# Output stage of a graph network in the turned layout, with the block sums scaled at the convolution's eviction

### What does this kernel compute?

```python
def _L1_gnn_ref(feature, src, dst, W_self, W_inter):
    ...
    h = feature * (out_deg ** (-0.5))[:, None]
    h_self = jax.ops.segment_sum(h[src], dst, num_segments=n)
    m_inter = h[src] * feature[dst]
    h_inter = jax.ops.segment_sum(m_inter, dst, num_segments=n)
    rst = h_self @ W_self + h_inter @ W_inter
    rst = rst * (in_deg ** (-0.5))[:, None]
    rst = rst + feature @ W_self
    return rst
h = jnp.maximum(_layernorm(x, axis=-1), 0.0)
x = x + _L1_gnn_ref(h, src, dst, L1_gnn_W_self, L1_gnn_W_inter)
```

### What was edited?

The eviction of a block in the convolution is cut into two activations of 128 columns, each with a column of `in_deg` as scale, so that `sums` holds scaled rows. The output stage loads them straight into `hs`. TensorE turns h and hs; ScalarE evicts only the turned h; VectorE forms product and sum from the turned hs in PSUM and the turned h in SBUF; GpSimd has no work. The matmuls of a group now run behind the turns of the group two later instead of one later, and VectorE's result two behind `combine`, after it in order.

```diff
--- before.py
+++ after.py
@@ -1736,12 +1736,16 @@
                         act.wait_ge(stored[a], 16 * (s // (AR // 2)))
                     act.wait_ge(grouped, act.snap(final[b % 16] & (2 * TILES - 1)))
                     act.sem_inc(held, 1)
-                    act.activation(acc[:, b % AR, :], banks[:, b % BR, 0:WIDE], ACT.Copy).then_inc(acc_ready, 1)
+                    rows = P if s < NG else NR
+                    for c in range(2):
+                        last = act.activation(acc[0:rows, b % AR, c * P:(c + 1) * P],
+                                              banks[0:rows, b % BR, c * P:(c + 1) * P], ACT.Copy,
+                                              scale=k["in_deg"][0:rows, 2 * b + c:2 * b + c + 1])
+                    last.then_inc(acc_ready, 1)
                     act.wait_ge(acc_ready, b + 1)
                     act.activation(banks[:, b % BR, 0:WIDE], zeros[:, :], ACT.Copy).then_inc(banks_clear, 1)
                     if b % 2:
-                        rows, to = ((P, k["sums"][s * 512:s * 512 + 512, :]) if s < NG
-                                    else (NR, k["sums"][P * NT:N, :]))
+                        to = k["sums"][s * 512:s * 512 + 512, :] if s < NG else k["sums"][P * NT:N, :]
                         act.dma_start(to.rearrange("(p t) d -> p (t d)", p=rows),
                                       acc[0:rows, 2 * a:2 * a + 2, :].rearrange("p a n -> p (a n)"))\
                             .then_inc(stored[a], 16)
@@ -1778,23 +1782,20 @@
 
         R = RING
         x2 = sb("x2", [P, R, 4, D])
-        total = sb("total", [P, R, 4, D])
         hs = sb("hs", [P, R, 4, D])
         h = sb("h", [P, R, 4, D])
-        plus = total
-        times = sb("times", [P, R, 4, D])
-        bothT = sb("bothT", [P, R, 2, 512])
+        hT = sb("hT", [P, R, 512])
+        plusT = sb("plusT", [P, R, 512])
+        timesT = sb("timesT", [P, R, 512])
         res = sb("res", [P, R, 4, D])
         x_landed = [sem(f"x_landed{i}") for i in range(R)]
-        sums_landed = [sem(f"sums_landed{i}") for i in range(R)]
+        hs_landed = [sem(f"hs_landed{i}") for i in range(R)]
         stored = [sem(f"stored{i}") for i in range(R)]
-        h_ready, hs_ready, plus_ready, times_ready = (
-            sem("h_ready"), sem("hs_ready"), sem("plus_ready"), sem("times_ready"))
-        plus_turned, times_turned, plusT_ready, timesT_ready, product_ready, res_ready, held = (
-            sem("plus_turned"), sem("times_turned"), sem("plusT_ready"), sem("timesT_ready"),
-            sem("product_ready"), sem("res_ready"), sem("held"))
+        h_ready, hs_turned, h_turned, hT_ready, plus_ready, times_ready, product_ready, res_ready, held = (
+            sem("h_ready"), sem("hs_turned"), sem("h_turned"), sem("hT_ready"), sem("plus_ready"),
+            sem("times_ready"), sem("product_ready"), sem("res_ready"), sem("held"))
         dve_held = sem("dve_held")
-        bank_plus, bank_times, bank_out = k["bank"][0:2], k["bank"][2:4], k["bank"][4:6]
+        bank_hs, bank_h, bank_out = k["bank"][0:2], k["bank"][2:4], k["bank"][4:6]
 
         with nc.Block() as block:
             @block.sync
@@ -1802,11 +1803,9 @@
                 def load(s):
                     free = s.ago(R)
                     if s.had(R):
-
-                        sp.wait_ge(plus_turned, free)
-                        sp.wait_ge(times_ready, free)
-                    sp.dma_start(total[0:s.rows, s.slot, 0:s.tiles, :], node_rows(k["sums"], s))\
-                        .then_inc(sums_landed[s.slot], 16)
+                        sp.wait_ge(hs_turned, free)
+                    sp.dma_start(hs[0:s.rows, s.slot, 0:s.tiles, :], node_rows(k["sums"], s))\
+                        .then_inc(hs_landed[s.slot], 16)
                     if s.kept:
                         return
                     if s.had(R):
@@ -1822,27 +1821,14 @@
                 walk(sp, NG, RING, [(0, load), (5, store)], NODE_SIZES, KEPT)
                 wait_stored(sp, stored)
 
-            @block.gpsimd
-            def _(pool):
-                def add_rows(s):
-                    r, n = s.rows, s.tiles
-                    pool.wait_ge(hs_ready, s.done)
-                    pool.wait_ge(h_ready, s.done)
-                    pool.tensor_tensor(plus[0:r, s.slot, 0:n, :], hs[0:r, s.slot, 0:n, :],
-                                       h[0:r, s.slot, 0:n, :], ALU.add).then_inc(plus_ready, 1)
-
-                walk(pool, NG, RING, [(0, add_rows)], NODE_SIZES)
-
             @block.scalar
             def _(act):
                 def norm(s):
                     r, n = s.rows, s.tiles
-                    free = s.ago(R)
                     if not s.kept:
                         act.wait_ge(x_landed[s.slot], s.moved())
                     if s.had(R):
-                        act.wait_ge(plus_ready, free)
-                        act.wait_ge(times_ready, free)
+                        act.wait_ge(h_turned, s.ago(R))
                     act.sem_inc(held, 1)
                     of = resident_rows(k, s) if s.kept else x2[0:r, s.slot, 0:n, :]
                     for j in range(n):
@@ -1855,31 +1841,25 @@
 
                 def evacuate(s):
                     w = s.width
-                    free = s.ago(R)
-                    for c, (bank, turned, ready) in enumerate(((bank_plus, plus_turned, plusT_ready),
-                                                               (bank_times, times_turned, timesT_ready))):
-                        act.wait_ge(turned, s.done)
-                        if s.had(R) and c == 0:
-                            act.wait_ge(product_ready, free)
-                        act.activation(bothT[:, s.slot, c, 0:w], bank[s.bank][:, 0:w], ACT.Copy)\
-                            .then_inc(ready, 1)
+                    act.wait_ge(h_turned, s.done)
+                    if s.had(R):
+                        act.wait_ge(plus_ready, s.ago(R))
+                    act.activation(hT[:, s.slot, 0:w], bank_h[s.bank][:, 0:w], ACT.Copy).then_inc(hT_ready, 1)
 
                 walk(act, NG, RING, [(0, norm), (2, evacuate)], NODE_SIZES, KEPT)
 
             @block.vector
             def _(dve):
-                def scale_sums(s):
-                    r, n = s.rows, s.tiles
-                    full, free = s.landed(), s.ago(R)
-                    dve.wait_ge(sums_landed[s.slot], full)
-                    dve.tensor_tensor(hs[0:r, s.slot, 0:n, :], total[0:r, s.slot, 0:n, :],
-                                      spread(cols(k["in_deg"], s, 4), D), ALU.mult).then_inc(hs_ready, 1)
-                    dve.wait_ge(h_ready, s.done)
-                    dve.wait_ge(hs_ready, s.done)
+                def combine(s):
+                    w = s.width
+                    dve.wait_ge(hs_turned, s.done)
+                    dve.wait_ge(hT_ready, s.done)
                     if s.had(R):
-                        dve.wait_ge(times_turned, free)
-                    dve.tensor_tensor(times[0:r, s.slot, 0:n, :], hs[0:r, s.slot, 0:n, :],
-                                      h[0:r, s.slot, 0:n, :], ALU.mult).then_inc(times_ready, 1)
+                        dve.wait_ge(product_ready, s.ago(R))
+                    dve.tensor_tensor(timesT[:, s.slot, 0:w], bank_hs[s.bank][:, 0:w], hT[:, s.slot, 0:w],
+                                      ALU.mult).then_inc(times_ready, 1)
+                    dve.tensor_tensor(plusT[:, s.slot, 0:w], bank_hs[s.bank][:, 0:w], hT[:, s.slot, 0:w],
+                                      ALU.add).then_inc(plus_ready, 1)
 
                 def result(s):
                     r, n = s.rows, s.tiles
@@ -1894,42 +1874,45 @@
                                       bank_out[s.bank][0:r, 0:n * D].rearrange("p (t f) -> p t f", t=n),
                                       of, ALU.add).then_inc(res_ready, 1)
 
-                walk(dve, NG, RING, [(3, result), (0, scale_sums)], NODE_SIZES, KEPT)
+                walk(dve, NG, RING, [(0, combine), (2, result)], NODE_SIZES, KEPT)
 
             @block.tensor
             def _(pe):
                 def turn(s):
                     r = s.rows
-                    free = s.ago(2)
-                    for rows, bank, ready, turned, read in (
-                            (times, bank_times, times_ready, times_turned, timesT_ready),
-                            (plus, bank_plus, plus_ready, plus_turned, plusT_ready)):
-                        pe.wait_ge(ready, s.done)
-                        if s.had(2):
-
-                            pe.wait_ge(read, free)
-                        for j in range(s.tiles):
-                            last = pe.transpose(bank[s.bank][:, j * r:(j + 1) * r],
-                                                rows[0:r, s.slot, j, :], k["ident"][0:r, 0:r])
-                        last.then_inc(turned, 1)
+                    pe.wait_ge(h_ready, s.done)
+                    if s.had(2):
+
+                        pe.wait_ge(hT_ready, s.ago(2))
```

(25 more changed lines are left out.)

### What did one profiled run look like?

One profiled execution on the slowest core, in us unless ns is written; L12 is line 12 of the kernel. 1 busy time (PEld: TensorE's weight loads), 2 busy tenths in 40 slices (PEclk: granted clock), 3 DMA queues, 4 the chain that ended last, 5 costly groups with the idle time before them and its releaser, 6 DMA issues. The chain is left out here.

```text
span 3587.5 us, 66537 instructions
## 1 busy us (share of the span) xinstructions
PE 2506.2 (70%) x14109; PEld 1930.6 (54%) x14109; DVE 2456.0 (68%) x9937; ACT 1881.1 (52%) x5510; POOL 2382.3 (66%) x2165
## 2 busy tenths in 40 slices
PE   4566666666666666666666989996334777887898
PEld 3455544545554554454456964443222665777888
DVE  9666666666666666666665656666886445567998
ACT  0455555555555555555552334445996012446887
POOL 0577777777777777777774557775731777774343
PEclk9888888888888888888887999997555799999999
DMA  8244444444444444444446950344697223344576
GB/s 334 71 90 90 90 87 86 89 89 90 90 91 88 89 90 89 90 90 87 88 86 204 367 207 1 109 154 147 200 372 261 65 83 104 124 139 144 174 251 222
DMA packets 316343, 486.40 MB, mean 136 GB/s; under 512 B 61963, under 2 KB 138923, under 8 KB 312727
## 3 DMA queue, kind: packets, MB, share of 16 engines
q1 hardware_dynamic: 193364, 350.90, 28.9%
q0 software_dynamic: 106336, 106.13, 16.5%
q10 hardware_dynamic: 16354, 26.27, 2.0%
HBM read 278.83 MB, written 204.24 MB: 135 GB/s over the span
## 5 line engine op out<-in xcount | busy, mean ns | idle before, releaser
L694 POOL DMA_INDIRECT rows_in<-in_x_dram,ends x782 | 768.6, 983 | 345.8 <-issue 237.2
L700 POOL DMA_INDIRECT table<-group,target x391 | 631.5, 1615 | 156.0 <-issue 119.2
L1761 PE MATMUL bank<-e_g,e_hot 128*128 x2344 | 395.0, 318 | 124.1 <-DVE e_hot L1722 109.6
L1632 POOL DMA_INDIRECT order<-pair,order_at x391 | 375.7, 961 | 154.7 <-issue 130.6
L1702 POOL DMA_INDIRECT e_g<-g,e_order x391 | 374.6, 958 | 122.0 <-issue 106.4
L1761 PEld LDWEIGHTS bank<-e_g,e_hot 128*128 128x128 f32 x2344 | 334.2, 209 | 185.0 <-issue 165.5
L1722 DVE TENSOR_SCALAR e_hot<-e_wide,e_key,block_base 128x256 f32<-128x256 f32 x586 | 258.7, 443 | 244.1 <-SPq L1685 96.2
L956 ACT ACTIVATE h<-rows_in,negmean 128x128 f32<-128x128 f32 (+1 forms) x782 | 249.8, 390 | 288.7 <-DVE negmean L747 285.2
L1080 PE MATMUL bank<-message,same 128*128 128x144 f32 (+1 forms) x782 | 190.6, 380 | 239.4 <-issue 119.7
L1063 PE MATMUL bank<-Wkv,hT 128*128 128x256 f32 (+1 forms) x782 | 293.3, 461 | 77.3 <-ACT hT L983 77.3
L1099 PE MATMUL bank<-base_high,ident_h 128*128 128x196 f16 x391 | 114.7, 293 | 318.1 <-DVE chosen L839 311.6
(11 more groups left out here) (229 smaller groups left out, 7535.9 us busy)
## 6 DMA issues: line engine op xcount, KB each, us to landing
table<-a_zeros SPq DMA_DIRECT2D x26, 1084.5 KB
b_acc<-table SPq DMA_DIRECT2D x97, 288.0 KB
attr<-in_edge_attr_dram SPq DMA_DIRECT2D x195, 128.0 KB, 2.1
xn<-in_x_dram SPq DMA_DIRECT2D x97, 256.0 KB
h_nodes<-hn SPq DMA_DIRECT2D x97, 256.0 KB
b_h<-h_nodes SPq DMA_DIRECT2D x97, 256.0 KB
d_xg<-in_x_dram SPq DMA_DIRECT2D x97, 256.0 KB
g<-d_g SPq DMA_DIRECT2D x97, 256.0 KB, 3.9
```

The source lines that it names most:

```text
L694: pool.indirect_dma_start(rows_in[0:s.rows, s.slot, j, end, :], None, x, bass.IndirectOffsetOnAxis(ends[0:s.rows, 2 * s.index + j, end:end ...
L700: pool.indirect_dma_start(table, bass.IndirectOffsetOnAxis(target[0:s.rows, 2 * s.index + j:2 * s.index + j + 1], 0), group[0:s.rows, s.sl ...
L1632: pool.indirect_dma_start(k["order"], bass.IndirectOffsetOnAxis(k["order_at"][0:r, t:t + 1], 0), k["pair"][0:r, t, :], None).then_inc(stor ...
L1761: last = pe.matmul(spans[:, bass.ds(bank + 4 * c, 4), :].rearrange("p a n -> p (a n)"), hot[:, i % HR, c * P:(c + 1) * P], rows, start=Fal ...
```

### How fast was the old version?

| | |
|---|---|
| time, median of 3 (lowest to highest) | 3592.93 us (3592.79 to 3594.76) |
| profiled execution, its time and span | 3589.25 us, 3587.5 us |
| granted TensorE clock, mean | 0.858 |
| busy over the span: TensorE, VectorE, ScalarE, GpSimd | 70%, 68%, 52%, 66% |
| first output-stage load issued, span's end | 3267.33 us, 3587.5 us |
| eviction of a block in the convolution, mean | 384 ns, 196 times |
| ScalarE's idle time before these evictions | 348.5 us |
| addition on GpSimd in the output stage | 1274 ns, 98 times |
| scaling of a group's sums on VectorE, mean | 679 ns, 98 times |
| eviction of a turned group, mean | 592 ns, 196 times |

### Did it help?

The kernel now needs 1.1% more time.

The changed kernel took 3633.16 us (3626.79 to 3638.74) against 3592.79 us of the kernel before: 1.0113 times as long, 95% interval 1.0099 to 1.0127. It is 40 us slower. Its profiled execution spans 3631.4 us, against 3587.5.

What follows compares the result with a forecast made beforehand. TensorE, at 2.71 us per group, was to replace VectorE's 3.13 us as the output stage's limit. Saving 41 + 3 us, less 8 for DMA and TensorE gaps and 4 for the convolution, gave 32 off 3593: 3561 us, range 3546 to 3577.

Steps and rivals of the forecast that it cites:

- VectorE had set the pace at 3.13 us: Output stage: VectorE's scaling, product and result take 3.13 us per group; without scaling, three instructions of 0.68 us, 2.07 us.
- TensorE would become the limit at 2.71 us: Output stage: TensorE's work, unchanged at 2.71 us per group, becomes the limit after the change.
- 0.42 us: Output stage: saving per group, 3.13 - 2.71 us, in 98 groups, 41 us.
- 3 us of filling: Output stage: about 3 us saved in filling and draining, on top of the 41 us.
- Its latencies are covered by two groups of lag: Output stage: two groups of lag cover TensorE's latencies, leaving its work of 2.71 us per group as the limit.
- expected to rise to 0.86 of its time and to cost 8 us: Output stage: DMA rises from 0.75 to about 0.86, sometimes late, and TensorE is not seamless; 8 us given back.
- 4 us were set aside for the longer eviction: Convolution: two activations replace one eviction of 0.38 us; banks are cleared later and bursts wait, 4 us.
- about 1.3 was reckoned: Convolution: ScalarE needs about 1.3 us per block, against 1.5 us per block late in that stage; it mostly fits.
- The way named as the strongest to a slower kernel: Convolution: every block waits for longer eviction and clearing, 0.5 us in 196 blocks, 98 us, giving 3651 us; slower, 0.03.

Runs made afterwards that it cites:

- the ring opened on both engines: Changed kernel with VectorE taking the result before product and sum, and ScalarE evicting the turned h one group behind the norm: 3543.1 us, 0.9871 of the kernel before.

### Why was the prediction wrong?

The forecast was 3561 us, 32 us faster; measured were 3633 us, 40 us slower.

The main cause: the change made VectorE's product depend on an eviction that ScalarE does two groups behind the norm (the activations that form h), while the product stayed in front of the result of an earlier group. So each load of x waited, by way of the store, the result, the product of a later group and its eviction, for the norm of the group only two before the one being loaded, and so for that group's load. Such a round takes 8.5 us (one in the trace: 3504.53 to 3513.04), so x came every 4.33 us per group, where the kernel before had 3.12. Over the groups that load x this cost 66.8 us, against 22.7 us gained where x is kept. With VectorE's order alone changed (the result taken before the product) the spacing was 2.90 us and the kernel took 3553.0 us; with the eviction alone moved to one group behind, 2.89 us and 3552.4 us; with both, 2.74 us and 3543.1 us, beside 3589.7 us for the kernel before.

Point by point:

- That VectorE had set the pace at 3.13 us, and would need about 2.07 us once the scaling and GpSimd's addition were gone: right. It measured 0.69 + 0.68 + 0.68 = 2.05 us.
- That TensorE would become the limit at 2.71 us: right where x is kept (turns start 2.66 us apart), and there the gain was 22.7 us, where 0.42 us for each of the 42 groups and 3 us of filling make 21. For the other 56 groups it was wrong.
- The step that failed: the waits between engines were put at nothing, with "Its latencies are covered by two groups of lag", where "its" is TensorE's. The lag was counted for TensorE alone; in its place the runs showed a round of 8.5 us with two groups in it, 4.33 us per group where 2.71 was forecast. A lag between two stages of one engine also says how late that engine frees what others wait for. The eviction stood two groups behind the norm before as well, and VectorE's product stood in front of the same result; what was new is that the product needed that eviction. The result frees x's buffer and stands in front of the store, and the store in front of the loads. That path has to be followed round to the load itself.
- DMA: expected to rise to 0.86 of its time and to cost 8 us. In the changed kernel it fell to 0.55, a consequence of the wait. With the ring opened on both engines it was at 0.87 between 3400 and 3520, as forecast, and the spacing 2.74 us against 2.66, which over the 56 groups is some 4 us and not 8. The kernel then took 3543.1 us, 46.6 us under the kernel before, where 32 were forecast: the sum was cautious for a pipeline that works, by about 5 us in TensorE's work (2.66 and not 2.71 us per group), 4 us here and 3 us in the convolution, which makes 12 of the 15 us.
- The convolution: 4 us were set aside for the longer eviction. It cost 0.8 us by the traces, and with that eviction put back as before (the scaling then left out) the kernel still took 3634.8 us. The two activations need 0.63 us per block, not up to 0.98, and with the clearing of the bank (76.0 us in all) ScalarE was busy for (122.5 + 76.0) / 196 = 1.01 us per block, where about 1.3 was reckoned. The way named as the strongest to a slower kernel, this eviction, was thus not the one; the real one was missing from the sum.

The load was issued when the ring let it, and 3.13 us of the round of 8.5 us shown passed between its issue and the start of the norm that needed it. On waiting for a transfer, the Trainium skill, "DMA: Bandwidth & Descriptors", section "Rules for kernel authors", advises to issue a DMA early and to wait on its semaphore late. The trace fits that advice from the other side: a load that could not be issued early was waited for. By the fit in the section "Anatomy of one DMA — SWDGE (gpsimd) path" of the same page of the Trainium skill, 2.0 us and bytes over 436e9, an estimate for 256 KB is 2.6 us. That fit is for transfers issued by GpSimd and this one was issued by SyncE; the trace has 3.13 us with the semaphore and others in flight, so the trace's figure is used.

### What carries over to other kernels?

When a stage is given another place, another lag or another input, follow one buffer round: from the load, over every in-order engine, to the wait in front of the next load, and count how many groups fit in. The time of one round over that count is a bound on the pace beside each engine's busy time, and it shows as a stage in which no engine and no queue is full. If a round is short of groups, moving one stage one place on one engine can be worth more than the whole rewrite: here one line took the kernel from 3633 to 3553 us, 80 us, where the rewrite with the ring open on both engines is 47 us faster than the kernel before.

### What did the runs show of the hardware?

- VectorE's product of 512 columns took 1768 ns with both inputs in SBUF and GpSimd adding beside it, and 690 ns with one input in PSUM and GpSimd idle. The trace before speaks for GpSimd as the cause and not for the source: the scaling, also with both inputs in SBUF but with GpSimd idle beside it, took 679 ns; and one product that began 0.37 us after GpSimd's addition (3287.42 against 3287.05) took 1.44 us, where those that began with the addition took about 1.8. No run took the addition alone away. The Trainium skill, "GPSIMD Engine Reference", section "Specifications", names an SBUF interface that GpSimd shares with VectorE, with contention where a VectorE instruction has two SBUF inputs; the numbers agree with it. The Trainium skill, "VectorE: DVE Perf Modes", section "The TRN2 errata — SBUF-src ops pay a fixed extra latency per instruction", gives (N + 151) / 0.96 ns for an fp32 sum of two tensors, an estimate of 691 ns for 512 columns. The trace has 679 ns for the sum and 690 ns for the product, each with one input in PSUM, so it agrees within 2%.
- A scaled eviction of 128 columns from PSUM took 363 ns, nearly as long as one of 256 columns without a scale (384 ns). In pairs they overlap: ScalarE was busy for 0.63 us per pair.
- Where TensorE waited in the changed kernel, its granted clock was 0.86 in the window 3440 to 3540, where the kernel before had 1.00 and TensorE 92.35 us of 100 busy, against 76.88. Some groups of four transposes took about 1.06 us there (3507.10) and not the 0.60 us of the kept part (3289.49), as at the lower of its two levels, 1.2 against 2.4 GHz. With the waits gone the window was at 1.00 again. What this fall adds to the time was not measured on its own; in the round shown, every step belongs to a transfer, ScalarE, VectorE or SyncE, and none to TensorE.
